# Retention's product as three terms of rounded halves from the fifth tile on

**Profiler page.** How to read it: one execution, slowest core, us unless ns; L and a number is a source line. 1 busy time by engine, 2 the same in 40 slices (tenths; PEclk the granted TensorE clock), 3 DMA queues, 4 the chain that set the end, 5 groups by cost and what they waited for, 6 DMA issues and landing times.

```text
span 3450.5 us, 67723 instructions
## 1 busy us (share of the span) xinstructions
PE 3308.2 (96%) x25221; PEld 2796.1 (81%) x25221; DVE 2609.4 (76%) x6178; ACT 2076.5 (60%) x4056; POOL 1272.1 (37%) x1076
## 2 busy tenths in 40 slices
PE   6999999999998999999999479999999999999999
PEld 4888888888887799999999357888888888888888
DVE  5877887788778865555554578888888888888884
ACT  4677777777765556565665345555555555555554
POOL 1333333332332366666664432233333333232320
PEclk8999999999999999999999689999999999999999
DMA  4332233212212444444443465555555555565541
GB/s 181 103 115 93 90 115 109 78 67 81 75 45 80 97 118 95 106 95 107 106 106 76 91 128 122 124 121 118 127 130 124 128 119 124 128 130 125 127 103 41
DMA packets 746053, 366.38 MB, mean 106 GB/s; under 512 B 551310, under 2 KB 696278, under 8 KB 745590
## 3 DMA queue, kind: packets, MB, share of 16 engines
q1 hardware_dynamic: 717246, 319.55, 36.7%
q0 software_dynamic: 28416, 42.49, 6.7%
q10 hardware_dynamic: 64, 0.02, 0.0%
HBM read 224.93 MB, written 135.99 MB: 105 GB/s over the span
## 4 chain that ended last, share of the span: by engine, by line
PE 86%; DVE 6%; ACT 2%; DMA 2%; issue 1%; POOL 1%; SPq 1%; PEldq 0%; PEld 0%; DVEq 0%; ACTq 0%; POOLq 0%
PE bank L1015 10%; PE bank L1813 10%; PE bank L1797 10%; PE bank L2495 10%; PE bank L2509 10%; PE bank L994 10%; PE bank L2466 6%; PE bank L130 5%; PE bank L971 3%; PE bank L2445 3%; PE bank L2477 2%; PE bank L2440 1%; ACT sides L1343 1%; PE bank L979 1%; PE bank L1007 1%
## 5 line engine op out<-in xcount | busy, mean ns | idle before, releaser
L1686 DVE TENSOR_TENSOR hidden_low<-bank,hidden_high 128x512 fp32r<-128x512 f32 x256 | 176.3, 689 | 262.2 <-ACT hidden_high L1396 261.9
L641 ACT ACTIVATE bank<-bank,b 128x512 f32<-128x512 f32 x256 | 172.6, 674 | 279.3 <-PE bank L994 279.0
L1389 ACT ACTIVATE bank<-bank,fc_bias 128x512 f32<-128x512 f32 x256 | 169.5, 662 | 263.2 <-PE bank L1797 263.2
L2253 ACT ACTIVATE bank<-bank,l_b 128x512 f32<-128x512 f32 x256 | 168.9, 660 | 238.6 <-PE bank L2495 238.4
L1015 PE MATMUL bank<-w_high,gT_low 128*128 128x256 f32 x1024 | 309.7, 302 | 2.9 <-DVE gT_low L782 2.9
L2509 PE MATMUL bank<-l_w_high,l_hidden_low 128*128 128x256 f32 x1024 | 307.6, 300 | 0.0
L2466 PE MATMUL bank<-bandT,window 128*32 128x96 f32 x5632 | 271.8, 345 | 22.3 <-DMA bandT<-bands 20.1
L1015 PE MATMUL bank<-w_high,gT_high 128*128 128x256 f32 x1024 | 289.3, 283 | 0.0
L1015 PE MATMUL bank<-w_low,gT_high 128*128 128x256 f32 x1024 | 289.3, 283 | 0.0
L2509 PE MATMUL bank<-l_w_low,l_hidden_high 128*128 128x256 f32 x1024 | 286.0, 279 | 0.0
L2509 PE MATMUL bank<-l_w_high,l_hidden_high 128*128 128x256 f32 x1024 | 285.6, 279 | 0.0
(11 more groups left out here) (402 smaller groups left out, 10718.8 us busy)
## 6 DMA issues: line engine op xcount, KB each, us to landing
bandT<-bands SPq DMA_DIRECT2D x352, 240.0 KB, 3.6
fc_full<-in_L_ffn_fc_wT SPq DMA_DIRECT2D x32, 1024.0 KB, 5.7
bands<-zeros SPq DMA_DIRECT2D x22, 768.0 KB, 8.3
x<-in_L_attn_x SPq DMA_DIRECT2D x32, 512.0 KB, 6.2
moe_output<-zeros SPq DMA_DIRECT2D x32, 512.0 KB, 7.1
moe<-moe_output SPq DMA_DIRECT2D x32, 512.0 KB, 6.9
x_after_retention<-x SPq DMA_DIRECT2D x31, 512.0 KB, 2.8
moe_input_and_gates<-xn SPq DMA_DIRECT2D x31, 512.0 KB, 7.7
```

What stands on the lines that cost most here:

```text
L641: e.activation(bank[:, :], bank[:, :], ACT.Gelu_apprx_tanh, bias=t.b1[:, f:f + 1]).then_inc(s("g_full"), 1)
L1686: v.tensor_tensor(t.hidden.low[:, n % SLICES, :], K.banks[t.bank["expand", i, f, 0]][:, :], t.hidden.high[:, n % SLICES, :], ALU.subtract) ...
```

**Timings so far.**

| what | value |
|---|---|
| time, median of 3 runs | 3453.37 us (3452.68 to 3454.29) |
| profiled execution | 3452.36 us, its span 3450.5 us |
| PE busy over the span | 3308.2 us (96%) |
| DVE, ACT, POOL busy | 2609.4, 2076.5, 1272.1 us |
| chain that ended last | PE 86%, DVE 6%, ACT 2%, DMA 2% |

**Computes.**

```python
h = _layernorm(x, axis=-1) * (1 + ca) + sa
sig = sigmoid(einsum('bsh,hk->bsk', h, W_ret) + b_ret)      # the product that changes
ret: xi = 0.5 * sig_t + 0.5 * carry, along the sequence
h = _layernorm(h + ret, ln1_scale, ln1_bias)
ffn = gelu(h @ W1 + b1) @ W2 + b2
x = x + ga * _layernorm(h + ffn, ln2_scale, ln2_bias)
# then: routing norm and logits, the experts, layer 1
```

**Change tried.** From the fifth tile on (`SPLIT_FROM = 4`) the product takes halves: ScalarE rounds `h1T` to its high half, GpSimd subtracts for the low half, and TensorE adds three products. `w_ret` is split once, in a step of its own (`take_ret`). The first four tiles keep the fp32 product. All places in the table and the banks' holding times have new values.

```diff
+EARLIER = {"h1_high": ("b_weights", 192), "h1_low": ("vectors", 64), ...}
 PLACES_B = {
-    "split": 32.61, "low": 33.17, "contract": 34.97, "load": 0.05, "stats_in": 4.27, "root_in": 10.64, "norm_in": 10.08,
-    "modulate": 14.7, "retain": (18.28, 20.14), "run": (21.91, 21.91), "norm_mid": 26.41, "stats_mid": 27.91, "root_mid": 29.06,
-    "norm_mid_end": 29.56, "affine_mid": 30.07, "sum_mid": 32.81, "load_rows": 31.36, "stats_out": 41.73, "root_out": 43.54,
-    "center_out": 41.82, "add_row": 41.56, "residual": 42.09, "stats_x1": 42.12, "root_x1": 44.51, "modulate_out": 43.64,
-    "squares": 44.02, "rms": 45.15, "root_rms": 45.64, "rms_norm": 49.08, "turn_out": 50.03, "route": 55.26,
+    "split": 32.93, "low": 33.35, "contract": 34.91, "load": 1.92, "stats_in": 8.09, "root_in": 9.31, "norm_in": 10.27,
+    "modulate": 15.11, "retain_high": 15.5, "retain_low": 15.56, "retain": (18.7, 20.69), "run": (21.9, 22.19), "norm_mid": 26.36,
+    "stats_mid": 28.33, "root_mid": 29.52, "norm_mid_end": 29.58, "affine_mid": 30.03, "sum_mid": 34.0, "load_rows": 36.13,
+    "stats_out": 41.66, "root_out": 41.59, "center_out": 41.87, "add_row": 39.52, "residual": 41.88, "stats_x1": 42.0,
+    "root_x1": 45.46, "modulate_out": 43.55, "squares": 44.06, "rms": 44.7, "root_rms": 45.57, "rms_norm": 47.9, "turn_out": 49.92,
+    "route": 55.21,
 }
+ONCE_B = [..., (42.0, "take_ret")]
+SPLIT_FROM = 4
 BANKS_B = {
-    "modulate": (2, 4.69), "norm_mid": (2, 4.89), "affine_mid": (2, 2.71), "retain": (1, 2.84), "turn_out": (2, 1.96),
-    "route": (1, 1.33), "expand": (1, 4.42),
+    "modulate": (2, 3.49), "norm_mid": (2, 7.77), "affine_mid": (2, 4.51), "retain": (1, 3.39), "turn_out": (2, 1.6),
+    "route": (1, 0.27), "expand": (1, 5.43),
 }
 # GpSimd
+        elif name == "take_ret" and i == 0:
+            e.wait_ge(*K.setup("scalar", "ret_high"))
+            e.tensor_tensor(t.ret_split.low[:, :, :], t.w_ret[:, :, :], t.ret_split.high[:, :, :], ALU.subtract).then_inc(s("pool_setup"), 1)
+        elif name == "retain_low" and i >= SPLIT_FROM:
+            for k in range(K.KD):
+                n = K.KD * (i - SPLIT_FROM) + k
+                e.wait_ge(*K.later("h1_high", n + 1))
+                e.tensor_tensor(t.h1_split.low[:, k, :], t.h1T[:, k, :], t.h1_split.high[:, k, :], ALU.subtract).then_inc(K.later("h1_low")[0], 1)
 # ScalarE
+        elif name == "take_ret" and i == 0:
+            e.wait_ge(s("rows_sent"), 32)
+            e.copy(t.ret_split.high[:, :, :], t.w_ret[:, :, :]).then_inc(s("scalar_setup"), 1)
+        elif name == "retain_high" and i >= SPLIT_FROM:
+            for k in range(KD):
+                e.wait_ge(s("h1T"), 2 * i + k + 1)
+                e.copy(t.h1_split.high[:, k, :], t.h1T[:, k, :]).then_inc(K.later("h1_high")[0], 1)
 # TensorE
-            for j in range(KD):
-                m = pe.matmul(bank[:, :], t.w_ret[:, j, k * P:(k + 1) * P], t.h1T[:, j, :], start=j == 0, stop=j == KD - 1)
+            if i < SPLIT_FROM:
+                for j in range(KD):
+                    m = pe.matmul(bank[:, :], t.w_ret[:, j, k * P:(k + 1) * P], t.h1T[:, j, :], start=j == 0, stop=j == KD - 1)
+            else:
+                if k == 0:
+                    pe.wait_ge(*K.setup("pool", "ret_low"))
+                    pe.wait_ge(*K.later("h1_low", KD * (i - SPLIT_FROM + 1)))
+                for j in range(KD):
+                    for n, (w, x) in enumerate(t.ret_split[:, j, k * P:(k + 1) * P].pairs(t.h1_split[:, j, :])):
+                        m = pe.matmul(bank[:, :], w, x, start=j + n == 0, stop=j == KD - 1 and n == 2)
```

More of the change, by code:

```diff
@@ L39 @@
     + [f"taken_turned{n}" for n in range(4)],
-    "scalar": ["c_tanh0", "c_tanh1", "mlp_high0", "mlp_high1"] + [event for n in range(2, ROUNDS + 1) for event in (f"signs{n}", *SCALAR_EXTRA.get(n, ()))] + [f"l1_mlp_high{n}" for n in range(4)],
+    "scalar": ["c_tanh0", "c_tanh1", "mlp_high0", "mlp_high1", "ret_high"] + [event for n in range(2, ROUNDS + 1) for event in (f"signs{n}", *SCALAR_EXTRA.get(n, ()))] + [f"l1_mlp_high{n}" for n in range(4)],
     "vector": ["router_zero", "minus_half", "c_silu0", "c_silu1", "mod_copied0", "field0", "cols0", "ret_bias"]
@@ L44 @@
     + [event for n in range(4) for event in (f"taken{n}", f"shares{n}")] + ["token_share"] + ["rows_split"] + [f"l1_mlp_low{n}" for n in range(4)],
-    "pool": ["ident_zero", "ident", "zeros", "gate_energy", "bias_rows_zero", "exponents", "pads0", "pads1", "windows", "bands"],
+    "pool": ["ident_zero", "ident", "zeros", "ret_low", "gate_energy", "bias_rows_zero", "exponents", "pads0", "pads1", "windows", "bands"],
 }
-EARLIER = {"l1_mlp0": ("mlp_in0", 16), "l1_mlp1": ("mlp_in1", 16), "l1_mlp2": ("cond1", 16), "l1_mlp3": ("cond_more", 32), "y_full": ("h_sum", 64), "chosen": ("lg", 33), "rows_found": ("xn", 33)}
+EARLIER = {"h1_high": ("b_weights", 192), "h1_low": ("vectors", 64), "l1_mlp0": ("mlp_in0", 16), "l1_mlp1": ("mlp_in1", 16), "l1_mlp2": ("cond1", 16), "l1_mlp3": ("cond_more", 32), "y_full": ("h_sum", 64), "chosen": ("lg", 33), "rows_found": ("xn", 33)}
 class Count:
@@ L323 @@
 ONCE_B = [(20.6, "mod_products"), (22.0, "mod_copies"), (22.3, "take_mlp", 0), (30.9, "fields"), (30.95, "gain", 0, 2), (31.0, "rows", 0),
-          (31.6, "take_mlp", 1), (32.3, "columns_one"), (35.3, "gain", 0, 5), (37.3, "gain", 1, 2), (39.3, "gain", 1, 5), (39.35, "rows", 1)]
+          (31.6, "take_mlp", 1), (32.3, "columns_one"), (35.3, "gain", 0, 5), (37.3, "gain", 1, 2), (39.3, "gain", 1, 5), (39.35, "rows", 1), (42.0, "take_ret")]
+SPLIT_FROM = 4
 def order_b(KF):
@@ L430, in later_retention_tiles @@
     t.x1, t.h2, t.xn = (K.ring(ctx, n, 2, [P, C, D]) for n in ("x1_", "h2_", "xn"))
+    t.ret_split, t.h1_split = K.split_tile(ctx, "w_ret", [P, K.KD, D]), K.split_tile(ctx, "h1T", [P, K.KD, t.GT])
     t.xnT = K.tile(ctx, "xnT", [P, C, D])
```

**Effect.** Slower: a run takes 2.5% more time than it did.

The changed kernel took 3537.91 us (median of 4 runs, 3535.46 to 3539.59) against 3453.02 us before: a ratio of 1.0246, 95% interval 1.0228 to 1.0263. The profiled execution took 3535.46 us, its span 3533.7 us. All of it lies in the retention stage. VectorE's last preparation for the routing (the copy into `early_count`) starts at 1151.1 us instead of 1066.4 us, 84.7 us later; from there to the end of the span it is 2382.6 us, against 2384.1 us before.

The account below looks back on a forecast made before the run. The prediction took TensorE to bound the kernel: 28 tiles saving 0.66 us each, 18.5 us, come off the 3453.02 us before, with nothing counted for moved places or the work beside TensorE. It gave 3435 us, between 3425 and 3446 us.

Parts of the forecast that it names:

- TensorE sets the pace in this stage: Steady stretches: TensorE busy 400.00 and 399.85 of 400 us at clock 1.00, so time taken from its work shortens the kernel.
- The product's saving: Product on TensorE from the fifth tile: 1.39 us per half instead of 1.72, 0.66 us per tile, 18.5 us over 28.
- What it adds lies beside that path: Per tile, 1.3 us of casts on ScalarE and 2.6 us of subtractions on GpSimd, of 31 us, beside TensorE's path.
- I count nothing: Moved places: may cost or give a few microseconds at the start, where TensorE is busy 71.90 of 100 us; counted as nothing.
- The rival: GpSimd's in-order queue delivers the low half late, TensorE waits 1.0 us in each of 28 tiles: 3463 us; slower, chance 0.05.

**Why the prediction was wrong.**

The main cause of the measured 85 us is a collision between VectorE and GpSimd. The moved places and the two added subtractions put rms_norm, a VectorE step with both tensor operands in SBUF, beside GpSimd's train of two subtractions, the addition of rows and two more subtractions. Its instructions took 1647 ns each on average instead of 607. The statistics of the next input and the low half of an MLP slice stand behind them in VectorE's queue, and TensorE waited for that low half once a tile, 2.6 us in most and up to 3.4 us. With rms_norm's one place moved from 47.9 to 49.3 and all else of the change kept, the kernel took 3435.51 us. With two steps of GpSimd moved out of rms_norm's way and the orders on TensorE, ScalarE and VectorE untouched, rms_norm took 692 ns an instruction and the kernel 3447.94 us.

- **TensorE sets the pace in this stage, and time taken from its work comes off the end.** Right for the kernel before, and right again once the collision was gone: then 16.1 us came off. In the changed kernel it no longer held, since TensorE idled some 30 us in each 400.
- **The product's saving of 0.33 us per half, 18.5 us in all.** Right: the six matmuls of a half hold TensorE for 1.36 us, forecast 1.39, against 1.72 us in fp32.
- **"What it adds lies beside that path": the step that failed.** The added casts and subtractions were weighed as a busy share per engine: 2.6 us of subtractions on GpSimd, which is idle six tenths of the time. The product that they serve never waited for them. But GpSimd's instructions also held up VectorE, which no busy share shows: rms_norm went from 607 to 1647 ns, and TensorE's waits for the low half from 2.9 to 74.9 us. The trace before had the sign: rms_norm's median was 472 ns, its mean 607 and its longest 2014 ns. In one tile of it the train ended 0.65 us into rms_norm, so there was no room for 2.6 us more of it.
- **"I count nothing" for the moved places, a few microseconds at the start.** Wrong in place and size. The start was no slower (TensorE busy 75.13 us of the first 100, before 71.90), but every tile paid: the new places with the fp32 product took 3470.65 us, 19 us over the kernel before. Place and work compound: the places alone cost 19 us, the split alone with the old places 4 us (what the product saves already taken off), both 85 us. What stands behind rms_norm matters too: with the old places it was nearly as slow as with the new places alone (1103 and 1177 ns), but without the statistics between it and the low half TensorE waited 6.1 us in all and not 17.9.
- **The rival, in which GpSimd's queue delivers the low half of the product's input late, 3463 us.** It looked at the right queue, but at the wrong victim: GpSimd's train made VectorE late, not the product.

The Trainium skill's page "SBUF — State Buffer", section "Who interferes with whom", says that a VectorE instruction with two SBUF inputs contends with a GpSimd instruction that reads SBUF. The Trainium skill says in the section "Summary: rules for kernel authors" of "SBUF — State Buffer" that the second of the two to issue is blocked until the first finishes. The traces agree: such instructions of rms_norm took 1232 to 2629 ns beside the train in one tile, where GpSimd's own took 1280 to 2595 ns, and 472 ns away from it. Read that way, the forecast would have had to ask which step of VectorE stands beside the train in the old timeline.

The sum closes by an estimate. TensorE's waits for the low half grew by 74.9 - 2.9 = 72.0 us. The granted clock was 0.97 between 100 and 1040 us, where the kernel before had 1.00, which is worth about 0.03 x 940 = 28 us, or 24 to 33 us, as the clock is read to two digits. Less the product's 18.5 us that makes 82 us, between 77 and 87, against the 84.7 us by which the stage ended later.

**What to carry to other kernels.**

Before work is added to GpSimd or moved in its queue, look at which VectorE instructions stand beside it in the timeline, those with two SBUF operands above all, and compare their mean with their median: a mean above the median, as rms_norm's 607 against 472 ns here, can be a collision that is already there. A busy share says whether an engine has time, not whether it will be in another's way. When a change moves many steps at once, look in the trace for the group whose mean duration grew, and move that one step before the whole is given up: one number was worth 102 us here.

**What the runs showed of the hardware.**

VectorE's instructions with other operands ran beside the same train undisturbed, with one kind of exception. In the changed kernel with rms_norm's place alone moved to 49.3, GpSimd's train and VectorE's timeline were:

```profile
604.76 2.53 POOL L574 TENSOR_TENSOR hT_low<-h_full,hT_high 128x512 fp32r<-128x512 f32 x2 [4.53 <-ACT hT_high L646]
607.24 2.41 POOL L578 TENSOR_TENSOR x<-x,rows_v 128x1024 f32<-128x1024 f32 x1
609.61 2.73 POOL L569 TENSOR_TENSOR h1T_low<-h1T,h1T_high 128x512 fp32r<-128x512 f32 x2
...
606.34 1.40 DVE L722 BATCH_NORM_STATS2 stats<-x 128x6 f32<-128x256 f32 x4
...
608.18 1.50 DVE L728 TENSOR_SCALAR less_mean_in<-moments_in 128x4 f32<-128x4 f32 x1
...
609.67 0.68 DVE L800 TENSOR_TENSOR gT_low<-bank,gT_high 128x512 fp32r<-128x512 f32 x1
```

The statistics (one SBUF operand) and the low half (one operand in PSUM, one in SBUF) kept their 1.4 and 0.68 us. The tiny product by -1 on 4 columns (`less_mean_in`), 0.17 us elsewhere, took 1.50 us and ended with GpSimd's long addition. With that addition and the subtractions for `h1T_low` moved in GpSimd's queue instead, another instruction on 4 columns (`var_out`) took 0.65 us on average instead of 0.17 beside the addition, and that was enough to keep TensorE waiting some 0.3 us in most tiles. The collision also cost GpSimd a little: the subtractions for `h1T_low` took 1475 ns beside rms_norm and 1289 ns when moved away from it.

TensorE's idle time cost more than itself. After a wait of 2.60 us the granted clock stayed at 1.00 in one tile, where the matmuls of 256 columns started 0.12 us apart; after a wait of the same length, 34 us later, it was 0.50 for 3 us, which is the lower of its levels, 1.2 GHz, and they started 0.21 us apart:

```profile
638.32 0.58 PE L1041 MATMUL bank<-w_high,gT_low 128*128 128x256 f32 x1 [2.60 <-DVE gT_low L800]
638.70 0.41 PE L1041 MATMUL bank<-w_low,gT_high 128*128 128x256 f32 x1
638.91 0.41 PE L1041 MATMUL bank<-w_high,gT_high 128*128 128x256 f32 x1
```

In the kernel before and in the four kernels with one part of the change altered, whose waits for the low half between 200 and 1000 us were 0.7 us at most, the granted clock was 1.00 in that stretch.
